# Bias of a deformable convolution added to x on ScalarE, and two low parts moved from TensorE to VectorE

**Profiler page.** The page is one execution under the profiler, slowest core; times in us unless marked ns, Lnnn a source line. Parts: engine busy times, 40 slices in busy tenths (PEclk is TensorE's granted clock), DMA queues, the critical chain, the costliest instruction groups (busy, mean ns, idle before and its releaser), DMA issues.

```text
span 3114.4 us, 73726 instructions
## 1 busy us (share of the span) xinstructions
PE 3018.9 (97%) x22944; PEld 2800.4 (90%) x22944; DVE 2782.3 (89%) x7881; ACT 2058.3 (66%) x3818; POOL 1387.3 (45%) x1166
## 2 busy tenths in 40 slices
PE   6996899999999999999999999999999999999998
PEld 6895799999999999999999999999999999999997
DVE  5787999999999999999999999999999999999984
ACT  6673666666666666676666666666666666667664
POOL 0004654544544455544545545454445545544430
PEclk9997999999999999999999999999999999999999
DMA  8887877777776777767777677677777777776750
GB/s 248 248 236 235 307 231 233 224 230 231 233 230 224 237 224 233 228 228 227 235 230 231 227 230 230 223 231 230 232 235 230 229 232 229 228 229 227 230 162 14
DMA packets 247780, 703.03 MB, mean 226 GB/s; under 512 B 41115, under 2 KB 74803, under 8 KB 247355
## 3 DMA queue, kind: packets, MB, share of 16 engines
q0 software_dynamic: 165888, 604.05, 60.1%
q1 hardware_dynamic: 81851, 98.46, 10.4%
HBM read 647.54 MB, written 54.87 MB: 226 GB/s over the span
## 4 chain that ended last, share of the span: by engine, by line
PE 86%; ACT 5%; DVE 3%; DMA 2%; SPq 2%; issue 2%; ACTq 0%; DVEq 0%; POOL 0%
PE ps L953 24%; PE ps L968 23%; PE ps L984 22%; PE ps L925 11%; ACT moe L473 2%; DMA sets<-xc 2%; PE ps L1025 2%; SPq L261 1%; PE ps L938 1%; DVE samp L676 1%; PE ps L1037 1%; ACT h_hi L485 1%; ACT work L393 1%; PE ps L878 1%; PE ps L1011 0%
## 5 line engine op out<-in xcount | busy, mean ns | idle before, releaser
L354 POOL DMA_INDIRECT work<-table,set_a x576 | 672.9, 1168 | 943.1 <-DVE samp L676 600.3
L354 POOL DMA_INDIRECT work<-table,set_b x576 | 712.1, 1236 | 680.4 <-DVE samp L676 571.7
L519 ACT ACTIVATE sT_hi<-ps 128x512 fp32r<-128x512 f32 x576 | 344.8, 599 | 815.3 <-PE ps L925 815.1
L953 PE MATMUL ps<-cw,sT_hi 128*128 128x256 f32 x4608 | 867.4, 285 | 0.3 <-ACT sT_lo L446 0.2
L953 PEld LDWEIGHTS ps<-cw,sT_hi 128*128 128x128 f32 x4608 | 739.2, 189 | 38.4 <-DVE sT_lo L682 2.2
L968 PE MATMUL ps<-tnT_hi,big 128*128 128x512 f32 x2048 | 765.1, 414 | 1.8 <-ACT moe L488 1.8
L984 PE MATMUL ps<-big,h_hi 128*128 128x256 f32 x4096 | 746.8, 280 | 6.1 <-DVE moe L714 6.0
L676 DVE SCALAR_TENSOR_TENSOR samp<-work,set_a,samp 128x256 f32<-128x256 f32 x1728 | 720.8, 476 | 7.3 <-ACT samp L440 4.2
L676 DVE SCALAR_TENSOR_TENSOR samp<-work,set_b,samp 128x256 f32<-128x256 f32 x1728 | 717.1, 476 | 3.9 <-ACT samp L440 0.8
L984 PEld LDWEIGHTS ps<-big,h_hi 128*128 128x128 f32 x4096 | 637.6, 188 | 15.6 <-issue 5.4
L953 PE MATMUL ps<-cw,sT_lo 128*128 128x256 f32 x2304 | 651.1, 283 | 0.0
(11 more groups left out here) (114 smaller groups left out, 3303.5 us busy)
## 6 DMA issues: line engine op xcount, KB each, us to landing
table<-work SPq DMA_DIRECT2D x128, 256.0 KB, 4.2
work<-in_x SPq DMA_DIRECT2D x32, 512.0 KB, 4.9
xc<-in_x SPq DMA_DIRECT2D x32, 512.0 KB, 5.8
out<-moe SPq DMA_DIRECT2D x64, 256.0 KB, 3.0
work<-table,set_a POOLq DMA_INDIRECT x576, 5.2
work<-table,set_b POOLq DMA_INDIRECT x576, 5.3
moe<-in_w SPq DMA_DIRECT2D x2, 2048.0 KB, 8.8
sets<-xc SPq DMA_DIRECT2D x32, 90.0 KB, 4.1
```

Of the source, the lines that this page charges most:

```text
L354: pool.indirect_dma_start(out=work[:, n % SLOTS, :], out_offset=None, in_=table_flat, in_offset=bass.IndirectOffsetOnAxis(ap=set_sb[n // H ...
L519: act.activation(sT_hi[:, m % 2, :, :, :].rearrange("p q k n -> p (q k n)"), bank(m % 2), ACT.Copy).then_inc(s_shi, 1)
L953: ins = pe.matmul(ps[:, 2 + j // 2, (j % 2) * C:(j % 2 + 1) * C], h[:, m % 2, q, k, :], cw[:, t, k, part * C:(part + 1) * C], start=False, ...
```

**Old kernel.**

- median of 3 runs: 3118.8 us (3118.49 to 3120.44)
- the profiled execution, its span: 3116.2 us, 3114.4 us
- busy share of the span: PE 97%, VectorE (DVE) 89%, ScalarE (ACT) 66%, GpSimd (POOL) 45%
- window 1500 to 1900 us, busy: PE 398.55, DVE 368.94, ACT 270.94, POOL 197.94 us
- one group in the loop: 87.15 us (the same step in the chain at 1568.91 and at 1656.06)
- low part on PE in window 1500 to 1900 (L938, 128x512): mean 390 ns, 23 times
- ScalarE copy of a 128x512 bank (L519, L446): mean 599 ns
- ScalarE first corner of a pair (L440, two of 128x256): 0.90 us
- granted clock of PE: 0.992 mean, 1.00 in the loop

**Reference program.**

```python
offset = conv3x3(_ln_c(x), offset_w) + offset_b            # 18 offsets for each position
for dy, dx in ((0, 0), (0, 1), (1, 0), (1, 1)):            # bilinear sampling, 9 taps
    vals = gather(xf, clip(y0 + dy, 0, H - 1) * W + clip(x0 + dx, 0, W - 1))
    sampled = sampled + vals * (w * valid)
conv = einsum('bckhw,ock->bohw', sampled, weight) + bias
x = x + conv
t = to_tokens(x)
n = _ln_t(t)
probs = softmax(n @ router_w.T);  rw, re = top_k(probs, 2);  rw = rw / rw.sum()
out = n
for e in range(8):
    out = out + combine[:, e:e+1] * (gelu(n @ w1[e] + b1[e]) @ w2[e] + b2[e])
x = from_tokens(t + out)
```

**Change tried.** The biases are held as one value for each partition (channel) and loaded at the start. ScalarE adds the convolution's bias to `xc` before PE transposes it (`x_and_bias`: for group 0 before its first corner, for the others in step 14 of the group before), and PE waits for that. ScalarE now also takes the two convolution banks to `x1` (`evacuate`, in step 10 for the first bank, in step 1 of the next group for the second), as a plain copy; VectorE no longer does. Pairs 2 and 9 leave `LOW_PE`, so that VectorE makes their low parts by a subtraction.

```diff
--- before.py
+++ after.py
@@ -37,9 +37,10 @@
 A_INIT = 8
 A_COMBT = 12
 
-LOW_PE = [0, 2, 8, 9, 10]
+LOW_PE = [0, 8, 10]
 LOW_DVE = [m for m in range(PAIRS) if m not in LOW_PE]
 A_FIN = A_L2 + 16
+M_XB = 14
 
 
 def build(nc, x, conv_w, conv_b, off_w, off_b, router_w, w1, b1, w2, b2, const, out):
@@ -99,10 +100,10 @@
         cst = sb("cst", [P, C_END])
         ident = cst[:, C_ID:C_SEL]
         neg = sb("neg", [P, P], f32r)
-        obias = sb("obias", [OM, 1])
+        biases = sb("biases", [P, 1 + CC])
+        obias, cbias = biases[0:OM, 0:1], biases[:, 1:1 + CC]
         b1_sb = sb("b1_sb", [P, NE, 2])
-        cbias_sb = sb("cbias_sb", [P, C])
-        cbias, b2_sb = cbias_sb[:, :], cbias_sb[0:3 * NE, :]
+        b2_sb = sb("b2_sb", [3 * NE, C])[:, :]
         small = sb("small", [P, 380])
         def sm(a, n):
             return small[:, a:a + n]
@@ -146,7 +147,7 @@
         s_gath = [sem(f"s_gath{n}") for n in range(SLOTS)]
         s_mul = sem("s_mul"); s_acc = sem("s_acc"); s_sT = sem("s_sT"); s_shi = sem("s_shi"); s_slo = sem("s_slo")
         s_neg = sem("s_neg"); s_slp = sem("s_slp"); s_stat = sem("s_stat"); s_ident = sem("s_ident")
-        s_conv = sem("s_conv"); s_ev = sem("s_ev"); s_xc = sem("s_xc"); s_xT = sem("s_xT"); s_cb = sem("s_cb")
+        s_conv = sem("s_conv"); s_ev = sem("s_ev"); s_xc = sem("s_xc"); s_xT = sem("s_xT"); s_cb = sem("s_cb"); s_xb = sem("s_xb")
         s_ve = sem("s_ve"); s_std = sem("s_std"); s_nb = sem("s_nb"); s_tn = sem("s_tn"); s_tnT = sem("s_tnT")
         s_tnhi = sem("s_tnhi"); s_tnneg = sem("s_tnneg"); s_tnlo = sem("s_tnlo")
         s_rt = sem("s_rt"); s_lm = sem("s_lm"); s_ex = sem("s_ex"); s_comb = sem("s_comb")
@@ -233,6 +234,8 @@
             sp.dma_start(stage_w[:, NC_:NC_ + NO_], off_w).then_inc(s_wload, 16)
             sp.dma_start(stage_w[:, NC_ + NO_:NC_ + NO_ + CC * NE], router_w).then_inc(s_wload, 16)
             sp.dma_start(b1_sb[:, :, :], b1).then_inc(s_bias, 16)
+            for k in range(CC):
+                sp.dma_start(cbias[:, k:k + 1], bass.AP(conv_b.tensor, k * P, [[1, P], [1, 1]])).then_inc(s_cb, 16)
             for n in range(3):
                 sp.dma_start(b2_sb[n * NE:(n + 1) * NE, :], b2).then_inc(s_bias, 16)
             sp.wait_ge(s_zero, ZEROS)
@@ -299,8 +302,6 @@
                     sp.wait_ge(s_elo, 1)
                     sp.dma_start(stage_e, w2).then_inc(s_stage, 16)
 
-            sp.wait_ge(s_b2, 1)
-            sp.dma_start(cbias, bass.AP(conv_b.tensor, 0, [[0, P], [1, C]])).then_inc(s_cb, 16)
             sp.wait_ge(s_set, 16 * G)
             load_again(0)
 
@@ -331,7 +332,7 @@
         @block.gpsimd
         def _(pool):
             pool.memset(zero_sb, 0.0).then_inc(s_zero, 1)
-            pool.memset(obias[:, :], 0.0).then_inc(s_zero, 1)
+            pool.memset(obias, 0.0).then_inc(s_zero, 1)
             for img in (img_hi, img_lo):
                 for edge in (img[:, :, 0, :], img[:, :, PY - 1, :], img[:, :, 1:PY - 1, 0],
                              img[:, :, 1:PY - 1, PX - 1]):
@@ -402,7 +403,7 @@
                     if not isinstance(i, int) or o >= 1:
                         act.wait_ge(a_ot, o)
                     act.activation(offs_sb.rearrange("p (h r) x -> p h (r x)", h=2), ps[0:OM, 4:6, 0:HR * PX],
-                                   ACT.Identity, bias=obias[:, 0:1]).then_inc(a_os, 1)
+                                   ACT.Identity, bias=obias).then_inc(a_os, 1)
 
             for i in range(A_PEEL):
                 if i == 1:
@@ -440,6 +441,17 @@
                     ins = act.activation(samp[:, m % 2, q, :], work[:, n % SLOTS, 0:C], ACT.Copy,
                                          scale=set_sb[h][:, at:at + 1])
                 ins.then_inc(s_mul, 1)
+
+            def x_and_bias(i):
+                act.wait_ge(s_xc, 16 * (i + 1))
+                for k in range(CC):
+                    ins = act.activation(xc[:, k, :], xc[:, k, :], ACT.Identity, bias=cbias[:, k:k + 1])
+                ins.then_inc(s_xb, 1)
+
+            def evacuate(i, h):
+                act.wait_ge(s_conv, PAIRS * i + LAST_PAIR[2 * h + 1] + 1)
+                act.activation(x1[:, 2 * h:2 * h + 2, :], bank(2 + h).rearrange("p (j c) -> p j c", c=C),
+                               ACT.Copy).then_inc(s_ev, 1)
 
             def samples_low(i, m):
                 act.wait_ge(s_neg, len(LOW_PE) * i + LOW_PE.index(m) + 1)
@@ -510,6 +522,12 @@
                         samples_low(i, m - 1)
                     elif prev and m == 0 and PAIRS - 1 in LOW_PE:
                         samples_low(i - 1, PAIRS - 1)
+                    if prev and m == A_STAT:
+                        evacuate(i - 1, 1)
+                    if next_ and m == M_XB:
+                        x_and_bias(i + 1)
+                    if samp_ and m == LAST_PAIR[1] + 2:
+                        evacuate(i, 0)
                     if prev:
                         short_steps(i - 1, m)
                     if samp_:
@@ -525,6 +543,8 @@
                     if prev:
                         experts(i - 1, m)
 
+            act.wait_ge(s_cb, 16 * CC)
+            x_and_bias(0)
             first_corner(0, 0, True)
             phase_b(0, True, False, False, True, True)
             phase_b(1, True, True, False, True)
@@ -683,15 +703,6 @@
                                   sT_hi[:, m % 2, :, :, :].rearrange("p q k n -> p (q k n)").bitcast(f32),
                                   ALU.subtract).then_inc(s_slo, 1)
 
-            def evacuate(i, h):
-
-                dve.wait_ge(s_conv, PAIRS * i + LAST_PAIR[2 * h + 1] + 1)
-                if h == 0:
-                    after(dve, s_init, 2 * i)
-                dve.tensor_tensor(x1[:, 2 * h:2 * h + 2, :], bank(2 + h).rearrange("p (j c) -> p j c", c=C),
-                                  cbias.rearrange("p (a c) -> p a c", a=1).broadcast_to([P, 2, C]),
-                                  ALU.add).then_inc(s_ev, 1)
-
             def statistics(i, h):
                 dve.wait_ge(s_ev, 2 * i + h + 1)
                 for j in (2 * h, 2 * h + 1):
@@ -724,8 +735,6 @@
 
 
                 if a == A_STAT:
-                    if r == 2:
-                        evacuate(g, 1)
                     if r == 3:
                         statistics(g, 1)
                     if r == 4:
@@ -833,10 +842,6 @@
                     for n, a in late(m):
                         if 0 <= a - A_L2 - 1 < 16:
                             add_expert(n, a - A_L2 - 1)
-                    if first and m == LAST_PAIR[1] + 2:
-                        dve.wait_ge(s_cb, 16)
-                    if samp_ and m == LAST_PAIR[1] + 2:
-                        evacuate(i, 0)
                     if samp_ and m == LAST_PAIR[1] + 3:
                         statistics(i, 0)
                 if prev:
@@ -945,7 +950,7 @@
                     if t == 0 and j % 2 == 0:
                         if not first:
                             pe.wait_ge(s_ev, 2 * i + j // 2 - 1)
-                        pe.wait_ge(s_xc, 16 * (i + 1))
+                        pe.wait_ge(s_xb, i + 1)
                         turn(2 + j // 2, [xc[:, k, jj * P:(jj + 1) * P] for jj in (j, j + 1) for k in range(CC)]).then_inc(s_xT, 1)
                     n = 0
                     for k in range(CC):
```

**After the run.** About level: a run takes 0.15% less time than it did.

| | before | after |
|---|---|---|
| median of 22 runs each, same chips | 3119.62 us | 3114.68 us (3112.10 to 3118.87) |
| ratio | | 0.9985, 95% interval 0.9978 to 0.9991 |
| the profiled execution, its span | 3116.2 us, 3114.4 us | 3118.87 us, 3117.1 us |
| first transpose of group 0's combine weights | 391.7 us | 404.4 us |
| period of a group, mean of groups 1 to 29 | 87.14 us | 86.81 us |

The change makes the kernel 4.9 us faster, 0.15%. The profiled execution after is one of the slowest of its kernel and the one before one of the fastest, so the two spans can't be subtracted; stretches inside them can. The transposes of the combine weights (one set in each group, on PE) serve as mile posts: the period is the time from group 1's to group 29's over 28, (2440.0 against 2430.7) / 28. Inside the loop of one execution the single groups lie within 0.1 us of each other.

What follows compares the result with a forecast made beforehand. The prediction took PE to bound the loop, busy 398.5 of 400 us. Its sum was 3118.8 - 15 (loop) + 6.4 (start) + 1.5 (new waits) = 3111.7 us; it forecast 3111.5 us, between 3105 and 3118.

Steps and rivals of the forecast that it cites:

- A low part is worth 0.23 us of PE, twice in 31 groups: In the loop on PE: groups 1 to 31 each lose two low parts, 62 x 0.24 = about 15 us gained.
- VectorE trades two evacuations for two low parts, so its load stays: In the loop on VectorE: two bank evacuations of 685 ns give way to two low parts of 681 ns; it stays 92% busy.
- New PE waits of 1.5 us over the loop: In the loop: pair 2's low part comes late on VectorE, just before the convolution needing it, adding 1.5 us of PE waits.
- The start costs 6.4 us; VectorE paces it: Start of the second phase: ScalarE waits for x before its first corner; second weights' conversion at 299.9 instead of 293.5 us.
- The feared other side: In the loop: both moved low parts show to PE in full, 37 us more, 3148 us; slower by over 0.2% had 0.11.

**Why the prediction was right in the outcome, and where its sum was not.**

The forecast was 3111.5 us, between 3105 and 3118; measured were 3114.68 against 3119.62 before. It came out faster, but by 0.15%, a little less than the 0.23% forecast. The sum behind it was a gain of 15 us in the loop, a loss of 6.4 us at the start of the second phase, and 1.5 us of new waits. Two of its steps missed, in opposite ways, and partly made up for each other, so that the time came out this near is in part luck.

**The main cause.** The kernel is faster because work went off PE's path in a loop that PE bounds, and by little because VectorE and the start give much of it back. The period of a group fell from 87.14 to 86.81 us, 10.1 us over 31 groups. In one group, by the starts of PE's instructions, about half of the 0.33 us is won by the transpose of pair 5 (the kernel after is 0.17 us ahead there), and the rest at pair 9, whose low part left PE. The two low parts alone, moved in the otherwise unchanged kernel, give a period of 86.84 us and a ratio of 0.9952 (0.9939 to 0.9966), more than the whole change. Moving the bias and the evacuations, with all low parts left on PE, gave a period of 87.00 us and a ratio of 1.0009 (1.0000 to 1.0019): that part brings nothing by itself. About half of the loop's gain is given back once, at the start of the second phase, because ScalarE adds the bias to the first x before it scales the first corner: with that addition put behind the first corners of four pairs, and nothing else altered, the ratio goes from 0.9985 to 0.9961, about 7.5 us.

**"A low part is worth 0.23 us of PE, twice in 31 groups."** This step was right as a price on PE. In the kernel before the matmul that makes one starts at 1555.98 and the next one at 1556.20:

```profile
1555.98 0.39 PE L938 MATMUL ps<-sT_hi,neg 128*128 128x512 f32 x1
1556.20 0.40 PE L984 MATMUL ps<-big,h_hi 128*128 128x256 f32 x2
```

From start to start it is 0.23 us on the mean in all eight kernels. PE's time in a group with its idle time taken off (the period times PE's busy share from 600 to 2900 us) was 86.77 us before, 86.61 with bias and evacuations moved, and 86.16 with both low parts moved besides: 0.45 us for the two, 0.23 each, and 14 us in 31 groups, where the prediction had 15. The section "Identifying the Most-Contended Engine" in the Trainium skill's page "Perfetto Trace Analysis" calls matmul busy time a poor measure since matmuls are pipelined; this trace agrees, with a record of 390 ns for an instruction that was worth 0.23 us.

**"VectorE trades two evacuations for two low parts, so its load stays."** The sum put the move of the evacuations at nothing, and that was a miss. In the kernel before VectorE empties the second bank just ahead of the last two corners of pair 1, and PE's transpose of that pair waits for them. With that bank emptied by ScalarE the stretch on PE is 0.47 us and not 0.63; with it given back to VectorE alone it is 0.63 again. That is the 0.16 us between 86.77 and 86.61, 5 us over the loop. The total load of VectorE did not matter: with both low parts and both evacuations on VectorE, 1.2 us more work in each group, the period was still 86.84 us.

**"New PE waits of 1.5 us over the loop."** This is the step that failed by most. PE now stands 0.63 us for VectorE's corners in every group, where it stood 0.32 us for ScalarE's normalized tokens. From 600 to 2900 us (26.4 groups) its idle time grew by 7.3 us, 0.28 us in a group and 8.6 us over the loop. The prediction had named the right place (pair 2's low part comes late on VectorE) but given it about a sixth of its price. The three terms give 0.45 + 0.16 - 0.28 = 0.33 us in a group, what the period fell by. PE's timeline before and after, from 1560 us on:

```profile
1572.26 1.09 PE L925 MATMUL ps<-cst,moe 128*128 128x128 f32 x8 [0.32 <-ACT moe L473]
```

```profile
1579.84 0.66 PE L930 MATMUL ps<-cst,samp 128*128 128x128 f32 x4 [0.63 <-DVE samp L696]
```

and VectorE's, after, which runs up to that instruction without a pause:

```profile
1575.34 0.68 DVE L702 TENSOR_TENSOR sT_lo<-ps,sT_hi 128x512 fp32r<-128x512 f32 x1
1575.94 0.68 DVE L714 TENSOR_TENSOR h_lo<-moe,h_hi 128x512 fp32r<-128x512 f32 x1
1576.54 0.87 DVE L725 SCALAR_TENSOR_TENSOR moe<-ps,small,moe 128x256 f32<-128x256 f32 x2
1577.33 2.46 DVE L696 SCALAR_TENSOR_TENSOR samp<-work,set_a,samp 128x256 f32<-128x256 f32 x6
```

L702 at 1575.34 is the low part of pair 2; the six corners behind it are those of pair 4, and PE takes them at 1579.84. Before, that first line is missing, and PE's matmuls do not stand for the corners of pair 4. With pair 2 back on PE and only pair 9 moved the wait is gone and the period is 86.83 us, as short as with both; with only pair 2 moved the wait is there and the period is 87.00 us, as with neither. Pair 2's move takes a step of 0.23 us off PE and adds 0.26 us of idle time (0.39 to 0.65 us in a group). That VectorE then stood 1.36 us for ScalarE's evacuation looked like the cause in the trace, and is not: with that bank emptied by VectorE again the wait, the period (86.84 us) and the time (ratio 0.9982) stayed.

**Two gains that do not add up.** By the transpose of pair 5 the kernel with bias and evacuations moved is 0.14 us ahead of the kernel before, the one with the low parts alone also 0.14, and the one with both 0.17. Ahead of pair 3's transpose the last had been 0.36 us ahead: PE comes to pairs 3 and 4 earlier and waits there for VectorE that much longer. So pair 2's low part is worth about 0.14 us on the kernel before and next to nothing once the second bank is off VectorE (with pair 2's alone moved besides, 0.18 us ahead at pair 5 and no gain in the period).

**"The start costs 6.4 us; VectorE paces it."** The sign and the cause are right. The prediction's own terms, added again, give 300.25 and not 299.9 us for the conversion of the second weights, so its step should have read 6.7 us. In the kernel after the conversion starts 17.8 us behind the landing of x, where the prediction had 16.1; before it was 9.7 us. So 8.1 us are lost up to there. In the traces the first combine weights' transpose lies at 391.7, 395.8 and 395.0 us in the three kernels whose first corner is not held back, and at 404.4, 406.0, 409.1, 402.8 and 402.5 us in the five where it is: 10.8 us between the means. By the times it is less: the loop's gain less the whole gain leaves 5.2 us for the kernel after, and 4 to 8 us for the other four in which the first corner is held back; the addition put later gave 7.5 us. The forecast lies inside what the times say and below what the traces say; the size is not settled more closely. What I had left out is seen in the windows. Busy us and instruction counts of PE, weight loads, VectorE, ScalarE and GpSimd, then the granted clock, DMA share and GB/s, first before, then after:

```profile
284.00:288.00 4.00, 4.00 (x19) 4.00 (x20) 2.91 (x7) 0.00 (x0) 3.11 (x3) 0.50 0.86 305
288.00:292.00 4.00, 3.75 (x30) 3.44 (x29) 2.19 (x6) 3.27 (x7) 2.87 (x3) 0.98 0.98 323
```

```profile
284.00:288.00 4.00, 0.00 (x0) 0.00 (x0) 0.07 (x1) 2.23 (x5) 0.00 (x0) 0.50 0.19 73
288.00:292.00 4.00, 1.09 (x4) 0.71 (x4) 4.00 (x11) 1.03 (x3) 1.03 (x2) 0.50 0.00 0
```

For these four microseconds next to nothing but ScalarE works, since GpSimd has filled its nine slots, and the DMA engines fall to a share of 0.19 and then 0.00. And the first pairs do not go at VectorE's 2.37 us: each waits in turn for VectorE, PE and ScalarE. PE does this at the granted clock 0.50, that is 1.2 GHz, after standing for 24.6 us; twelve convolution matmuls take 2.56 us there and 1.43 us at 2.4 GHz. Before, PE also started at 0.50, but VectorE and ScalarE had pairs in hand. The section "Part 1: The HAM clock gate" of the Trainium skill's page "TensorE: Matmul & The Clock Gate" says that the slow clock is the default and activity releases it; the trace agrees, 0.50 while PE stands, 0.98 to 1.00 once it has worked. What the clock adds to the cost of the start was not measured apart.

**The feared other side.** That both low parts would show in full on PE (3148 us) did not come: with pair 9's alone moved PE has no new wait at all, and pair 2's adds 0.26 us of idle time in a group and not 0.6.

**Left open.** Pair 9's low part took a step of 0.23 us off PE and the period fell by 0.17; which instruction takes the other 0.06 us was not found. The kernel with the low parts alone gained 13.6 us by the medians, and the period gives 9.4 of them; with five runs that may be scatter. And the cost of the start is known only to between 4 and 11 us.

**What to carry to other kernels.**

When work goes from the engine that bounds a loop to one that feeds it, ask for each piece which instruction it stands ahead of on the new engine and whether the bounding engine waits for that one; the sum of busy times does not answer this (here one piece was worth 0.17 us in a group and its twin nothing). A list of the waits of the bounding engine is not enough either: the 0.16 us that one evacuation cost were in none of them and showed only in the distance from one start to the next. Work that is spread over a loop can have a cost of its own in the first pass, where it sits behind a transfer: put it as late as its reader allows. An engine that waits longer is not yet the cause of another's wait; here its next step began at the same time either way.

**What the hardware showed that I had not expected.**

GpSimd's recorded busy time for the same gathers rose when low parts went to VectorE: 1146 us of the 2300 from 600 to 2900 before, 1148 with bias and evacuation moved, 1217 and 1219 with one low part moved besides, 1284 with both, 1222 with the low parts alone. Before, GpSimd stands 988 us of these 2300 for free slots, after 821 us, so it has room, and this cost nothing that the periods show. The records of this engine are rough; the cause was not tried.
